# Scaling the attention exponentials on ScalarE instead of VectorE in a decoder layer

## What was changed

The four scalings of a turn leave VectorE's program. They become four activations on ScalarE, after its rotary and query copies and ahead of its copy mix_hi. VectorE keeps the reciprocal of the row sums, at the place where it stood.

```diff
@@ scalar
+            def normalise(j, h):
+                act.wait_ge(inv_ready, j + 1)
+                for q in range(QB):
+                    row = probs_at(h, q, 0, SEEN[q])
+                    last = nc.scalar.activation(row, row, ACT.Copy, scale=row_inv[:, h, q:q + 1])
+                last.then_inc(probs_ready, 1)
...
                         if kind in ("rope", "query"):
                             front_one(kind, p, a, index + i)
+                    normalise(j, s % 2)
                     if back:
                         mix(j - 1, (s - 1) % 2)
@@ vector
-            def normalise(j, h):
+            def invert(j, h):
                 dve.wait_ge(exp_done, NG * (j + 1))
                 nc.vector.reciprocal(row_inv[:, h, :], row_sum[:, h, :]).then_inc(inv_ready, 1)
-                dve.wait_ge(inv_ready, j + 1)
-                for q in range(QB):
-                    row = probs_at(h, q, 0, SEEN[q])
-                    last = nc.vector.tensor_scalar(row, row, row_inv[:, h, q:q + 1], None, ALU.mult)
-                last.then_inc(probs_ready, 1)
@@ even turns
                         use(("query",))
-                        normalise(j, 0)
+                        invert(j, 0)
                         if back:
                             mix(j - 1, 1)
@@ odd turns
-                        normalise(j, 1)
+                        invert(j, 1)
                         use(("query",))
                         mix(j - 1, 0)
```

## The program it belongs to

```python
scores = jnp.einsum('bhqd,bhkd->bhqk', query, key_s) * SCALE
scores = jnp.where(causal[None, None], scores, -jnp.inf)
probs = jax.nn.softmax(scores.astype(jnp.float32), axis=-1)
attn = jnp.einsum('bhqk,bhkd->bhqd', probs, v)
attn = attn.transpose(0, 2, 1, 3).reshape(B, S, H * VD)
return attn @ o_w.T
```

## The kernel as it stood

| what | before |
|---|---|
| time, median of 3 (lowest to highest) | 2225.43 us (2220.57 to 2226.38) |
| profiled execution: span | 2222.1 us |
| PE busy, whole span | 2042.5 us (92%) |
| DVE busy, whole span | 1188.0 us (53%) |
| ACT busy, whole span | 709.7 us (32%) |
| first and last start of the scaling (L780) | 114.7 and 916.0 us |
| instructions of the scaling (L780) | 256 |

### Profiler output for the unedited kernel

How to read it: one execution, slowest core, us unless ns; L and a number is a source line. 1 busy time by engine, 2 the same in 40 slices (tenths; PEclk the granted TensorE clock), 3 DMA queues, 4 the chain that set the end, 5 groups by cost and what they waited for, 6 DMA issues and landing times. The chain is left out here.

```text
span 2222.1 us, 27736 instructions
## 1 busy us (share of the span) xinstructions
PE 2042.5 (92%) x10012; PEld 1695.6 (76%) x10016; DVE 1188.0 (53%) x2459; ACT 709.7 (32%) x1579; POOL 369.5 (17%) x472
## 2 busy tenths in 40 slices
PE   7699999999999999653559999999999999999997
PEld 6578888888888888542437888888888888888886
DVE  5577777777777777788874222222222222222254
ACT  4344444444444444332542121212212121221211
POOL 1212211112211112012221030301203030020300
PEclk9899999999999999865779999999999999999999
DMA  5100000000000000210001010100101010010011
GB/s 175 51 13 14 13 13 12 13 12 25 0 25 13 12 0 1 90 62 19 0 1 57 1 57 0 57 0 0 57 0 57 0 51 5 0 57 0 0 38 38
DMA packets 37929, 57.62 MB, mean 26 GB/s; under 512 B 2432, under 2 KB 14592, under 8 KB 37888
## 3 DMA queue, kind: packets, MB, share of 16 engines
q1 hardware_dynamic: 37888, 57.11, 7.5%
HBM read 52.91 MB, written 4.19 MB: 26 GB/s over the span
## 5 line engine op out<-in xcount | busy, mean ns | idle before, releaser
L1509 DVE TENSOR_TENSOR h<-up_bank,silu 128x512 f32<-128x512 f32 x128 | 88.5, 691 | 447.3 <-ACT silu L1408 447.1
L1408 ACT ACTIVATE silu<-gate_bank 128x512 f32<-128x512 f32 x128 | 76.6, 598 | 655.0 <-PE up_bank L89 655.0
L87 PE MATMUL gate_bank<-xt_hi,hi_gate 128*128 128x512 f32 x512 | 200.1, 391 | 3.2 <-DVE h L1509 3.2
L88 PE MATMUL gate_bank<-xt_lo,hi_gate 128*128 128x512 f32 x512 | 199.9, 390 | 0.0
L89 PE MATMUL gate_bank<-xt_hi,lo_gate 128*128 128x512 f32 x512 | 199.8, 390 | 0.0
L89 PE MATMUL up_bank<-xt_hi,lo_up 128*128 128x512 f32 x512 | 199.3, 389 | 0.0
L88 PE MATMUL up_bank<-xt_lo,hi_up 128*128 128x512 f32 x512 | 199.2, 389 | 0.0
L89 PE MATMUL down_bank<-hi_down,h_lo 128*128 128x512 f32 x512 | 199.2, 389 | 0.0
L88 PE MATMUL down_bank<-lo_down,h_hi 128*128 128x512 f32 x512 | 199.2, 389 | 0.0
L87 PE MATMUL down_bank<-hi_down,h_hi 128*128 128x512 f32 x512 | 199.2, 389 | 0.0
L87 PE MATMUL up_bank<-xt_hi,hi_up 128*128 128x512 f32 x512 | 199.2, 389 | 0.0
(11 more groups left out here) (284 smaller groups left out, 4726.5 us busy)
## 6 DMA issues: line engine op xcount, KB each, us to landing
raw_gate<-in_w_g SPq DMA_DIRECT2D x8, 1024.0 KB, 5.2
raw_up<-in_w_u SPq DMA_DIRECT2D x8, 1024.0 KB, 7.3
raw_down<-in_w_d SPq DMA_DIRECT2D x8, 1024.0 KB, 6.9
res<-in_x SPq DMA_DIRECT2D x4, 1024.0 KB, 7.8
raw_o<-in_w_o_t SPq DMA_DIRECT2D x8, 512.0 KB, 4.0
w_rows<-in_w_gate_up SPq DMA_DIRECT2D x4, 1024.0 KB, 6.1
out_y<-res SPq DMA_DIRECT2D x8, 512.0 KB, 3.2
x_t<-in_x_t SPq DMA_DIRECT2D x3, 1024.0 KB, 5.6
```

The costliest lines, as they stand in the source:

```text
L87: nc.tensor.matmul(out, w_hi, x_hi, start=start, stop=False)
L88: nc.tensor.matmul(out, w_hi, x_lo, start=False, stop=False)
L1408: nc.scalar.activation(silu[:], gate[f % 2][:], ACT.Silu).then_inc(silu_ready, 1)
L1509: nc.vector.tensor_tensor(h[:], up[f % 2][:], silu[:], ALU.mult).then_inc(h_ready, 1)
```

## Measured

Change in run time: +0.64%.

| what | before | after |
|---|---|---|
| median (lowest to highest) | 2225.84 us (2220.57 to 2226.38), 4 runs | 2238.31 us (2235.70 to 2241.33), 4 runs |
| ratio of the times, 95% interval | | 1.0064 (1.0050 to 1.0078) |
| span of the profiled execution | 2222.1 us | 2235.9 us |
| first score matmul of turn 0 to that of turn 63 | 796.45 us | 809.27 us |

The kernel became slower. The medians lie 12.5 us apart, and the ratio of the times is 1.0064; it is not the quotient of the two medians, which would be 1.0056. Nearly the whole loss lies in the attention: the spans of the two traces differ by 13.8 us, and between the first score matmuls of its first and its last turn they differ by 12.8 us.

The account below looks back on a forecast made before the run. The prediction took TensorE to bound the attention. To 2225.4 us it added 5 us, about 4 from seven turns with a wq split and 1 from the other even turns, for 2230 us, range 2223 to 2239 us.

Parts of the forecast that it names:

- TensorE bounds the attention and the work taken off VectorE wins almost nothing: Attention, 200 to 900 us: TensorE busy 699.13 of 700 us, so removing four VectorE operations, 1.27 us, wins almost nothing.
- the 80 us of the forecast: VectorE over the whole kernel: 80 us less work, which could at best shorten few waits at the attention's start.
- In turn 6 the late mix_hi delays the wq split, and the front matmul of turn 7 waits for it: Even turns with a wq split: TensorE's rotary front waits some 0.4 us, later work perhaps 0.2; seven turns, about 4 us.
- the 0.2 us allowed for what follows in the turn: After the delayed rotary front: later maxima, exponentials and residual adds may cost TensorE 0.2 us more.
- The other even turns slip by about 1 us and lose 1 us in all: Even turns without a wq split: about 1 us slip, largely absorbed by VectorE's lighter load; 1 us for all.
- Odd turns slip by 0.3 us or less and TensorE doesn't see it: Odd turns: a slip of 0.3 us or less that TensorE doesn't see, so no loss was counted.
- The sum, 2225.4 + 5 = 2230 us, a loss within 0.3%: Whole kernel: 2230 us, a loss too small to clear 0.3%; within 0.3% had chance 0.57.
- the story for 2236 us: ScalarE's scaling takes 1.8 us, all 32 even turns cost 0.3 us; slower by over 0.3% had chance 0.40.

## Afterwards

### Why the prediction was half right

The main cause: moved to ScalarE ahead of the copy mix_hi, the scaling holds that copy back by 0.5 us in odd turns and by up to 1.6 us in even ones; VectorE's mix_lo, the weight splits and the next maxima follow late, and TensorE loses 1.9 us in each of seven pairs of heads: 1.75 us in the turns behind the weight splits and 0.16 us in turn 5, behind a late residual add. With the scaling left on ScalarE but put behind mix_hi, the kernel took 2223.07 us against 2224.55 before (ratio 0.9997, 0.9986 to 1.0008): the whole loss of 12.5 us is one of order. With the scaling left ahead of mix_hi but VectorE's weight splits moved ahead of mix_lo, it took 2223.46 us (ratio 1.0000, 0.9990 to 1.0009): of what stands behind mix_lo, the splits carry most of the loss.

Step by step:

- *TensorE bounds the attention and the work taken off VectorE wins almost nothing.* Right. TensorE was busy for 699.13 of 700 us from 200 to 900 us. VectorE became 96 us less busy, not the 80 us of the forecast, since the scaling takes 1.76 us in odd turns and not the 1.27 us of an even one. The only gain in the trace is 0.4 us in the last pair of heads.
- *In turn 6 the late mix_hi delays the wq split, and the front matmul of turn 7 waits for it.* Right, and undersized: 0.6 us a pair was forecast, turn 7 grew by 0.81 us. The term that was too small is the scaling, estimated at 1.5 to 1.6 us and measured at 1.82 us before the next copy can start, 1.92 us in all. The front matmul slipped by 0.62 us instead of 0.4; the 0.2 us allowed for what follows in the turn came out at 0.19 us. The estimate was taken from plain copies of a PSUM bank, and four activations with a per-partition scale cost more than that.
- *The other even turns slip by about 1 us and lose 1 us in all.* Right in size, though the slip was 1.25 to 1.62 us and no way for the loss was given. A slip of an even turn arrives in the odd turn behind it, and there turn 5 grew by 0.16 us a pair, 1.1 us in all, while turns 1 and 3 did not grow. The way was the residual add: TensorE writes the third output tile into the bank of the first, and the add that empties this bank ended 0.42 us later. With only the even turns scaled on ScalarE turn 5 was as long (16.11 us) and the kernel took 2232.32 us (ratio 1.0036, 1.0022 to 1.0050).
- *Odd turns slip by 0.3 us or less and TensorE doesn't see it.* This is the step that failed, a term put at nothing. The slip was 0.5 us, again by the longer scaling, and TensorE saw it: turn 6 grew by 0.51 and turn 0 by 0.43 us a pair, 6.6 us over seven pairs, half of the loss. Behind mix_lo VectorE splits weights in turns 5 and 7, and then come the maxima, the exponentials, pt_lo and the mix matmuls of the next turn. On that chain turn 6 had no slack, as the weight loads of its mix matmuls already waited up to 0.4 us for pt_lo before the change, and turn 0 had 0.1 us. A slip of 0.3 us would have been seen too. With only the odd turns scaled on ScalarE the kernel took 2231.30 us against 2224.55 (ratio 1.0036, 1.0022 to 1.0050), where this step would have had no loss.
- *The sum, 2225.4 + 5 = 2230 us, a loss within 0.3%.* Missed: 2238.31 us, a ratio of 1.0064 (1.0050 to 1.0078). By the turn lengths the three terms were 5.7 us for turn 7, 1.1 us for turn 5 and 6.6 us for turns 6 and 0, against 4, 1 and 0. The time lay inside the range of 2223 to 2239 us, but close to its end, and a loss within 0.3% had been called the likeliest. That it lay inside was in part luck: the story for 2236 us, a scaling of 1.8 us that costs all 32 even turns 0.3 us, had the duration right and the place wrong. Of the even turns only those ahead of turns 5 and 7 cost anything, and half of the loss comes from odd ones.

On the length of the scaling, the groups of the changed kernel (busy us and mean ns of one activation). First the scaled forms, then a plain copy from a PSUM bank, all of them from 200 to 900 us, and two plain copies that read SBUF, over the whole span:

```profile
L691 ACT ACTIVATE probs<-probs,row_inv 128x512 f32<-128x512 f32 x54 | 38.3, 708 | 0.0
L691 ACT ACTIVATE probs<-probs,row_inv 128x384 f32<-128x384 f32 x54 | 32.5, 601 | 0.0
L691 ACT ACTIVATE probs<-probs,row_inv 128x256 f32<-128x256 f32 x54 | 26.7, 494 | 0.0
...
L698 ACT ACTIVATE pt_hi<-prob_bank 128x512 fp32r<-128x512 f32 x54 | 32.6, 604 | 0.0
...
L1413 ACT ACTIVATE h_hi<-h 128x512 fp32r<-128x512 f32 x128 | 81.0, 633 | 115.2 <-DVE h L1512 115.2
L1403 ACT ACTIVATE hi_gate<-raw_gate 128x512 fp32r<-128x512 f32 x32 | 19.8, 617 | 0.0
```

At 512 columns the scaled activation takes 708 ns, a plain copy 604 ns from PSUM and 617 to 633 ns from SBUF; VectorE did the same scaling in 477 ns. The Trainium skill, page "ScalarE: Activation LUTs", section "What ACT_TABLE_LOAD costs", puts an ACTIVATE with one pointer operand (a value for each partition, as the scale is here) at about 280 ns plus 0.833 ns a column, with 93 ns less for each pair back to back. By that page four activations of 1280 columns come to an estimate of 4 x 280 + 0.833 x 1280 - 3 x 93 = 1907 ns, and the trace agrees with 1.92 us.

### What to carry to other kernels

When an operation moves to another engine, look first at what stands behind it in that engine's program. Here the load that it took along cost nothing at the right place and 12.5 us at the wrong one. Follow the first instruction behind it to its consumer on the next engine, then through that engine's queue until TensorE is reached, and do this for every kind of turn; a busy share of TensorE near 100% says that waits are short now, not that there is slack to spend. Put work whose result is wanted late behind what is wanted soon: with the scaling moved behind mix_hi all 12.5 us were back.

### What the runs showed of the hardware

Nothing contradicts what the trace of before had shown, but one size was not expected: scaling rows of 128 to 512 columns by a per-partition factor takes ScalarE 1.92 us for four activations, against 1.27 us on VectorE in an even turn and 1.76 us in an odd one. At 512 columns the scaled activation is 75 to 91 ns longer than plain copies that also read SBUF (708 against 633 and 617 ns), and those are 13 to 29 ns longer than one that reads PSUM (604 ns). Whether the scale operand alone makes up the difference was not tried, nor why VectorE scales faster in even turns.
